# Binarised depthwise 3x3 convolution with group norm: whole-pixel loads over 128 partitions, and channel halves worked in left and right sides

## What was changed

The tile `pixels` replaces the three slots. It has 128 partitions and, for each side (left and right 56 columns, plus one column of the neighbour side, copied by ScalarE), three places for a half of the channels. A load brings 28 columns of both channel halves, 256 channels of a pixel side by side, into two neighbouring places, and takes 128 rows, of which the last 16 are the next image's first and are not used (the last image takes 112). Stores still take one half of the channels and 112 rows. An image is worked as first half left, first half right, second half left, second half right, in 32 steps of 16 channels on 56 columns; each sum, sign and matmul instruction covers 56 or 57 columns, so there are twice as many, and the adds stay as many. The bands are rebuilt for each image, because both halves of an image now follow each other. Loads of the next image's left side are issued after the current image's first half, left side, has been added and stored; the second half of an image is stored after its last add.

The diff, cut:

```diff
-UNITS = HALVES * IMAGES
-SLOTS = 3
+SIDES = 2
+SW = W // SIDES
 ...
+PC = PAIR * GC
+HALF_STEPS = SIDES * PAIRS
+STEPS = HALVES * HALF_STEPS
 ...
-        slots = sb("slots", [H, SLOTS, W, HC], F32)
+        pixels = sb("pixels", [FULL, SIDES, SW + 1, 3, HC], F32)
 ...
+            def load(i, j):
+                rows = FULL if i < IMAGES - 1 else H
+                side, cols = chunk(j)
+                low = 0 if i % 2 else 1
+                sp.dma_start(pixels[0:rows, side, cols, low:low + 2, :],
+                             x_rows[i * H:i * H + rows, j * CW:(j + 1) * CW, :].rearrange(
+                                 "r w (t c) -> r w t c", t=HALVES)).then_inc(loaded[side], 16)
+
+            def store(i, j, at, half, stored):
+                side, cols = chunk(j)
+                sp.dma_start(out_rows[i * H:(i + 1) * H, j * CW:(j + 1) * CW,
+                                      half * HC:(half + 1) * HC],
+                             pixels[0:H, side, cols, at, :]).then_inc(stored[j], 16)
+
+            def store_second(i):
+                sp.wait_ge(added, STEPS * (i + 1))
+                for j in range(CHUNKS):
+                    store(i, j, second(i % 2), 1 - i % 2, second_stored)
 ...
+            for i in range(IMAGES):
+                if i:
+                    store_second(i - 1)
+                for side in range(SIDES):
+                    sp.wait_ge(added, STEPS * i + PAIRS * (side + 1))
+                    here = range(side * 2, side * 2 + 2)
+                    for j in here:
+                        store(i, j, FIRST, i % 2, first_stored)
+                    if i + 1 < IMAGES:
+                        for j in here:
+                            sp.wait_ge(first_stored[j], 16 * (i + 1))
+                            if i:
+                                sp.wait_ge(second_stored[j], 16 * i)
+                            load(i + 1, j)
+            store_second(IMAGES - 1)
 ...
+            def channel(sums_to, moving, g, c, side):
+                for dw in (1, 0, 2):
+                    at = g * GROUP_BYTES + (dw * GC + c) * H
+                    lo = max(0, 1 - dw - side)
+                    hi = min(SW, SW + 2 - dw - side)
+                    off = dw - 1 + side
+                    product = nc.tensor.matmul(sums_to[:, lo:hi], bands[:, at:at + FULL],
+                                               moving[:, lo + off:hi + off],
+                                               start=dw == 1, stop=dw == 2)
+                return product
 ...
+            def image(i, odd):
+                dve.wait_ge(edge_saved, SIDES * (i + 1))
+                for s in range(LEAD):
+                    sign(i, s, odd)
+                for s in range(STEPS):
+                    if s + LEAD < STEPS:
+                        sign(i, s + LEAD, odd)
+                    ahead = s + 1 - HALF_STEPS
+                    if s == HALF_STEPS:
+                        for g in range(PAIR):
+                            build(1 - odd, g)
+                    if 0 < ahead < PAIRS:
+                        for g in range(ahead * PAIR, (ahead + 1) * PAIR):
+                            build(1 - odd, g)
+                    add(i, s, odd)
```

More of the change, by code:

```diff
@@ L20 @@
 GROUPS = HC // GC
-UNITS = HALVES * IMAGES
-SLOTS = 3
+SIDES = 2
+SW = W // SIDES
 CHUNKS = 4
 CW = W // CHUNKS
-FIRST_CHUNKS = 1
-STORE_LEAD = 1
 PAIR = 2
 PAIRS = GROUPS // PAIR
-MEAN_LEAD = 2
+PC = PAIR * GC
+HALF_STEPS = SIDES * PAIRS
+STEPS = HALVES * HALF_STEPS
+SUMS = SIDES * HALVES * GROUPS
+MEANS = HALVES * PAIRS
 LEAD = 2
 SIGN_BUFS = 4
+SIGN_BYTES = PC * (SW + 1)
 CONV_BUFS = 3
@@ L35 @@
 GROUP_BYTES = MATS * H + FULL - H
-PERIOD = 8
+PERIOD = 4
+FIRST = 1
 def conv_preact(nc: bass.Bass, x: bass.AP, kern: bass.AP, out: bass.AP):
     kern_rows = kern.rearrange("a b c m -> a (b c m)")
+    x_rows = x.rearrange("b h w c -> (b h) w c")
+    out_rows = out.rearrange("b h w c -> (b h) w c")
     TC = TAPS * C
@@ L48, in sem @@
             return ctx.enter_context(nc.semaphore(name))
-        slots = sb("slots", [H, SLOTS, W, HC], F32)
+        pixels = sb("pixels", [FULL, SIDES, SW + 1, 3, HC], F32)
         bands = sb("bands", [H, GROUPS * GROUP_BYTES], FP8)
         pattern = sb("pattern", [H, C // GC, MATS, PERIOD], FP8)
-        signs = sb("signs", [H, SIGN_BUFS, QUADS, W + 2, QC], FP8)
-        stats = sb("stats", [H, SLOTS, GROUPS], F32)
-        unread = sb("unread", [H, 2, W, GC], U8)
+        signs = sb("signs", [H, SIGN_BUFS, SIGN_BYTES], FP8)
+        sums = sb("sums", [H, SIDES, HALVES, GROUPS], F32)
+        means = sb("means", [H, HALVES, GROUPS], F32)
+        unread = sb("unread", [H, 2, SW, GC], U8)
         averager = sb("averager", [H, H], F32)
@@ L58, in conv_preact @@
         mask = sb("mask", [H, H], U8)
-        conv = [ctx.enter_context(nc.psum_tensor(f"conv{i}", [FULL, GC, FULL], F32))
+        conv = [ctx.enter_context(nc.psum_tensor(f"conv{i}", [FULL, GC * FULL], F32))
                 for i in range(CONV_BUFS)]
@@ L63, in conv_preact @@
                     for q in range(2)]
-        loaded = [sem(f"loaded{s}") for s in range(SLOTS)]
-        stored = [[sem(f"stored{s}_{j}") for j in range(CHUNKS)] for s in range(SLOTS)]
+        loaded = [sem(f"loaded{s}") for s in range(SIDES)]
+        first_stored = [sem(f"first_stored{j}") for j in range(CHUNKS)]
+        second_stored = [sem(f"second_stored{j}") for j in range(CHUNKS)]
         taps_cleared = sem("taps_cleared")
@@ L69, in conv_preact @@
         averager_ready = sem("averager_ready")
-        borders_ready = sem("borders_ready")
         mask_step = sem("mask_step")
@@ L74, in conv_preact @@
         bands_ready = sem("bands_ready")
+        edge_saved = sem("edge_saved")
         sums_ready = sem("sums_ready")
@@ L87, in conv_preact, with second, side_signs @@
         PW = PERIOD // 4
-        block = ctx.enter_context(nc.Block())
[L91 to L97, removed]
+        def second(odd):
+            return 0 if odd else 2
+        def side_signs(s):
+            return signs[:, s % SIGN_BUFS, :].rearrange("p (q w c) -> p q w c", q=PC // QC, c=QC)
@@ L99, in _, with columns, place @@
+        def columns(side):
+            return slice(side, side + SW)
+        def place(half, odd):
+            return FIRST if half == 0 else second(odd)
+        block = ctx.enter_context(nc.Block())
         @block.sync
         def _(sp):
[L101 to L121, removed]
+            def chunk(j):
+                side = j // 2
+                return side, slice(side + j % 2 * CW, side + (j % 2 + 1) * CW)
@@ L124, in _ @@
+            def store_second(i):
+                sp.wait_ge(added, STEPS * (i + 1))
+                for j in range(CHUNKS):
+                    store(i, j, second(i % 2), 1 - i % 2, second_stored)
+            load(0, 0)
             sp.wait_ge(taps_cleared, 2)
@@ L134, in _ @@
                                  ).then_inc(taps_loaded, 16)
[L135 to L147, removed]
+            for j in range(1, CHUNKS):
+                load(0, j)
+            for i in range(IMAGES):
[13 more added lines that the diff above has]
+            store_second(IMAGES - 1)
+            for j in range(CHUNKS):
+                sp.wait_ge(first_stored[j], 16 * IMAGES)
+                sp.wait_ge(second_stored[j], 16 * IMAGES)
         @block.gpsimd
@@ L164, in _ @@
             nc.gpsimd.tensor_copy(mask[:, :], in_band[:, :]).then_inc(mask_step, 1)
-            for b in range(SIGN_BUFS):
-                nc.gpsimd.memset(signs[:, b, :, 0, :], 0.0)
-                nc.gpsimd.memset(signs[:, b, :, W + 1, :], 0.0).then_inc(borders_ready, 1)
         @block.scalar
         def _(act):
[L172 to L176, removed]
@@ L178, in unit_sums, with side_sums @@
-            def unit_sums(u, slot, round_, after_first=True):
-                act.wait_ge(loaded[slot], 16 * CHUNKS * (round_ + 1))
+            def side_sums(i, side, k, at, after_first):
                 for g in range(GROUPS):
-                    if after_first or g >= 2:
-                        act.wait_ge(sums_ready, u * GROUPS + g - 1)
+                    n = k * GROUPS + g
+                    if after_first or n >= 2:
+                        act.wait_ge(sums_ready, i * SUMS + n - 1)
@@ L183, in unit_sums @@
                     nc.scalar.activation(unread[:, g % 2, :, :],
[L184 to L193, removed]
@@ L194, in _ @@
-            for u in range(UNITS // SLOTS * SLOTS, UNITS):
-                unit_sums(u, u % SLOTS, u // SLOTS)
+                                         pixels[0:H, side, columns(side), at,
+                                                g * GC:(g + 1) * GC],
+                                         ACT.Copy,
+                                         accum_out=sums[:, side, k % HALVES, g:g + 1]
+                                         ).then_inc(sums_ready, 1)
+                    if side == SIDES - 1 and g % PAIR == PAIR - 1:
```

(129 more changed lines are left out.)

## What the kernel has to compute

```python
def _gn(v, G=32, eps=1e-5):
    B_, H_, W_, C_ = v.shape
    g = v.reshape(B_, H_, W_, G, C_ // G)
    m = jnp.mean(g, axis=(1, 2, 4), keepdims=True)
    s = jnp.var(g, axis=(1, 2, 4), keepdims=True)
    return ((g - m) / jnp.sqrt(s + eps)).reshape(v.shape)

# conv: xq = where(v >= 0, 1, -1); kq = the same of the 3x3x256x1 kernel;
# depthwise (feature_group_count=256), stride 1, padding SAME
x = x + conv(_gn(x), L0_conv_kernel)
```

## Where the time went without the edit

| | before |
|---|---|
| median of 3 runs | 1511.78 us (1507.36 to 1519.43) |
| profiled execution, time | 1511.64 us |
| profiled execution, span | 1509.9 us |
| mean granted TensorE clock | 0.758 of full speed |
| VectorE busy | 867.1 us (57%) |
| TensorE matmul busy | 828.4 us (55%) |
| ScalarE busy | 530.1 us (35%) |
| DMA, mean over the span | 274 GB/s, 9 tenths or more in each of 40 slices |

### Its profile

The page is one execution under the profiler, slowest core; times in us unless marked ns, Lnnn a source line. Parts: engine busy times, 40 slices in busy tenths (PEclk is TensorE's granted clock), DMA queues, the critical chain, the costliest instruction groups (busy, mean ns, idle before and its releaser), DMA issues.

```text
span 1509.9 us, 32179 instructions
## 1 busy us (share of the span) xinstructions
PE 828.4 (55%) x12800; PEld 797.3 (53%) x12800; DVE 867.1 (57%) x1062; ACT 530.1 (35%) x1281; POOL 4.2 (0%) x18
## 2 busy tenths in 40 slices
PE   0794466536565644764455656447653656464570
PEld 0784366536465544664455646447653556463570
DVE  6894466436664645664656636556643666264670
ACT  0562334413343323343233424224441334243340
POOL 1000000000000000000000000000000000000000
PEclk9996778757876777786678858777866787577885
DMA  9999999999999999999999999999999999999999
GB/s 224 237 264 277 279 264 282 280 282 283 270 291 278 274 275 282 277 290 272 276 279 270 291 273 290 284 268 282 285 282 274 281 264 279 268 271 276 282 268 250
DMA packets 807521, 414.20 MB, mean 274 GB/s; under 512 B 4236, under 2 KB 807052, under 8 KB 807388
## 3 DMA queue, kind: packets, MB, share of 16 engines
q1 hardware_dynamic: 807388, 412.09, 110.4%
HBM read 206.55 MB, written 205.52 MB: 273 GB/s over the span
## 4 chain that ended last, share of the span: by engine, by line
DMA 55%; SPq 32%; PE 5%; issue 3%; DVE 2%; ACT 0%; DVEq 0%; ACTq 0%
DMA out_dram<-slots 52%; SPq L102 20%; SPq L106 12%; PE conv L231 4%; DMA slots<-x_dram 4%; DVE slots L291 1%; DVE signs L280 1%; SPq L132 1%; ACT unread L183 0%; PE averages L209 0%; DVE bands L249 0%; SPq L140 0%; DVEq L43 0%; SPq L111 0%; ACT stats L175 0%
## 5 line engine op out<-in xcount | busy, mean ns | idle before, releaser
L231 PE MATMUL conv<-signs,bands 112*128 112x112 fp8e4 x12288 | 792.8, 228 | 63.7 <-issue 36.9
L231 PEld LDWEIGHTS conv<-signs,bands 112*128 112x128 fp8e4 x12288 | 749.2, 106 | 87.5 <-issue 76.3
L183 ACT ACTIVATE unread<-slots 112x896 uint8<-112x896 f32 x512 | 481.7, 942 | 576.0 <-DMA slots<-x_dram 576.0
L280 DVE TENSOR_SCALAR signs<-slots,stats 112x896 fp8e4<-112x896 f32 x512 | 348.6, 681 | 493.1 <-ACT stats L175 492.8
L291 DVE TENSOR_TENSOR slots<-slots,conv 112x896 f32<-112x896 f32 x512 | 554.0, 1082 | 97.5 <-PE conv L231 96.8
L209 PE MATMUL averages<-stats,averager 112*112 112x2 f32 x512 | 92.5, 250 | 576.4 <-ACT unread L183 542.1
L209 PEld LDWEIGHTS averages<-stats,averager 112*112 112x112 f32 x512 | 81.7, 204 | 583.5 <-ACT unread L183 510.1
L175 ACT COPY stats<-averages 112x2 f32<-112x2 f32 x256 | 41.0, 160 | 356.1 <-PE averages L209 356.1
L183 ACT ACTIVATION_READ_ACCUMULATOR unread<-slots 112x1 f32 x512 | 95.8, 187 | 0.0
L273 DVE TENSOR_TENSOR bands<-mask,pattern 112x672 uint32<-112x672 uint32 x32 | 25.9, 850 | 0.0
L252 DVE TENSOR_SCALAR bands<-bands 112x6144 f32<-112x6144 f32 x1 | 3.4, 3360 | 10.7 <-DMA bands<-kern_dram 10.7
(11 more groups left out here) (5 smaller groups left out, 0.5 us busy)
## 6 DMA issues: line engine op xcount, KB each, us to landing
slots<-x_dram SPq DMA_DIRECT2D x128, 1568.0 KB, 14.3
out_dram<-slots SPq DMA_DIRECT2D x128, 1568.0 KB, 14.3
bands<-kern_dram SPq DMA_DIRECT2D x6, 126.0 KB
bands<-kern_dram SPq DMA_DIRECT2D x2, 84.0 KB
bands<-kern_dram SPq DMA_DIRECT2D x2, 42.0 KB
```

The lines of the kernel that those rows point to most:

```text
L183: nc.scalar.activation(unread[:, g % 2, :, :], slots[:, slot, :, g * GC:(g + 1) * GC], ACT.Copy, accum_out=stats[:, slot, g:g + 1]).then_i ...
L231: product = nc.tensor.matmul(sums_to[:, c, 0:W], bands[:, at:at + FULL], signs[:, g % SIGN_BUFS, c // QC, dw:dw + W, c % QC], start=dw == ...
L280: nc.vector.tensor_scalar(signs[:, g % SIGN_BUFS, :, 1:W + 1, :], slots[:, slot, :, g * GC:(g + 1) * GC].rearrange("p w (q c) -> p q w c", ...
```

## Measured

Change in run time: +8.8%.

| | before | after |
|---|---|---|
| median | 1509.57 us (1503.26 to 1519.43, 4 runs) | 1643.13 us (1639.94 to 1645.82, 4 runs) |
| ratio of after to before | | 1.088, 95% interval 1.081 to 1.094 |
| profiled execution, span | 1509.9 us | 1643.3 us |

The kernel became 9% slower. First the page of the kernel after, as in the earlier trace rows: the clock and the transfers in 40 slices, the packets, the queue, the chain that ended last, and the groups of the convolution, adds, signs and band builds.

A forecast was written before the change was run, and what follows sets the result against it. The prediction took transfers to bound the kernel: 15 cycles of about 86 us (1290 us), about 50 us ahead, about 80 and 23 us behind, sum 1443 us. It predicted 1440 us, 8 times in 10 between 1365 and 1525.

The forecast's parts named there:

- an image would need 85 us of them: Transfers per image: 47 us of stores plus 38 us of loads, 85 us, against 94 us before.
- a 1 KB packet: Load packets: about 228,000 of 1 KB, taken at 43 ns each between 30 and 60 ns, 613 us in all.
- a cycle would be 86 us: Per image: the next image's loads end as this one's work does, about 86 us, 15 times, 1290 us.
- The work of an image: TensorE's work per image: 81 to 84 us if the 55 ns stays whole, as much as the transfers.
- a floor of 55 ns: TensorE, per weight load and matmul: part of the 55 ns looks like a floor that 56 columns may not shorten.
- VectorE, band builds included: VectorE per image: signs, adds and 16 band builds of 0.85 us need about 73 us, below the transfers' 85.
- The ends: Outside the cycles: taps and first load about 50 us ahead; last work about 80 us and store 23 us behind.
- The strongest way to the other side: Loads: 1 KB packet at 58 ns, 99 us of transfers per image, about 1630 us; slower by over 1% had 0.16.
- The matmul floor above 60 ns: TensorE's matmuls: a floor above 60 ns would have an effect similar to the dearer packet's, about 1630 us.

## Afterwards

### Why the prediction was wrong

**The main cause.** The kernel took 1643.13 us against 1509.57 before, because the new order puts compute between the transfers. After an image's right side lands, no store of that image may leave until the eight steps of its first half, left side (16 channels on 56 columns each), are done, and the next load may not start until that store has landed. For that time the queue held only the stores of the previous image's second half, 12.8 MB / 2 at 285 GB/s, 22.5 us. The eight steps ended 28 us after the landing, and the DMA stood nearly still for 8 us of every image (53 GB/s from 656 to 664 us). Making just these steps lighter, with one tap instead of three in them, took 57 us off the time; leaving out the sums and averages in front of and between all steps took 109 us off, with the same transfers, and hardly anything was left of the standstill (272 GB/s at its place). In the first image, which has no earlier stores to send, the DMA moved 2 GB/s for 28 us, and the next landing still came after 97.8 us, as in the others. The kernel before kept three independent slots, and SyncE waited for computed data 10.5 us in all.

By what an image took, the loss has two parts. An image took 92.9 us before and 98.6 after: 15 times, 85 us. The other 48 us lie in the ends, where nothing overlaps the work: 165 us of the time after lie ahead of the first landing and behind the last, against 116 us that 15 x 92.9 leaves before.

**That the transfers bound it, and an image would need 85 us of them: right.** With loads alone (684 to 696 us) the DMA moved 350 GB/s, so 14.7 MB are 42 us and a 1 KB packet is 47 ns (I had taken 43). Stores ran at 280 to 286 GB/s (645 to 655 us), about 45 us. Together 87 us. Before, both directions mixed took 92.9 us per image (28 units between two like points of the queue, 1300.8 us). The gain was real, 6 us an image, and it needed both parts of the load: with 112 rows the kernel took 1776.65 us, with 512 B packets 1770.47 us.

**That a cycle would be 86 us: the step that failed.** The sum took 85 us of transfers and up to 84 us of work per image and let the larger stand, as if either could always run. They form a chain: landing, eight steps, store, load, and in the same way on the right side. A cycle measured 98.6 us: 87 of transfers, 8 to 9 of standstill, and the rest in smaller gaps, such as between a store's landing and the load that waits for it. 12.6 us too few, 15 times, is 189 us of the 203 us by which the forecast missed. I had the pieces: eight steps with TensorE at 2.5 to 2.6 us each, plus the first sums, come to about 23 us against 22.5 us of stores, so there was no slack left for anything.

The work of an image was mis-sized as well, at 81 to 84 us; from landing to last add it took 89 to 99 us. That it still ended just before the next landing, as forecast, is luck: both were longer than forecast. It did not set the cycle: with the band builds left out, 12 us of VectorE's work per image, the cycle fell from 98.6 to 98.0 us.

**That a matmul might keep a floor of 55 ns: wrong at full clock, and it did not matter.** At full clock 48 pairs of weight load and matmul on 56 columns took 1.37 us, counted from the end of the averages before them, 28.5 ns each. But the eight steps that mattered ran at a granted clock of 0.50, 1.2 GHz, after TensorE had idled 7.5 us: 48 in 2.26 us counted in the same way, 47 ns each, which is 56 columns at that clock, and 0.71 us of averages behind every one. A step took 2.96 us there and 1.95 us at full clock. So with their averages these steps were no faster than the floor would have made them, for another reason. By the Trainium skill (TensorE: Matmul & The Clock Gate, "Wait — 56ns, not 53.3ns?"), starts come no closer than about 25 ns however few the columns, and a half-clock matmul takes its columns at 1.2 GHz; the 28.5 and 47 ns of this case agree.

**That VectorE, band builds included, stays below the transfers at 73 us an image: right.** It was busy 1131.0 us, 71 us an image. Without the band builds the kernel took 1626.37 us; the cycle went from 98.6 to 98.0 us, and most of the gain was in the last image, which nothing covers.

**The ends: 50 us ahead, right; 80 us of work and 23 us of stores behind, measured 115 together.** Nothing covers the last image's work, and without the band builds this end took 99 us.

**The strongest way to the other side** was named as a 1 KB packet at nearly twice the price, with 1630 us. The time came close to that number, but its mechanism did not occur: the packet cost 47 ns, not 58. The matmul floor above 60 ns, named beside it, did not occur either.

**What stays open.** How much of the standstill the low clock alone makes was not shown: 56 extra matmuls before these steps did not keep the clock up during them and cost 34 us. Idle time before the landing is not the whole reason for the low clock: in that run TensorE was busy up to 1150.8 us, after a landing at 1149.7, and the clock still fell from 1.00 to 0.50. No kernel was run that keeps all the work and issues the transfers in another order, so that the standstill can be removed is not shown. Such a kernel would hardly have been faster than the one before: less 15 times 8 us, 1643 us would be about 1520, an estimate. With the means left out, which also took work away, it still took 1533.67 us, 160 us of it ahead of the first landing and behind the last.

### What to carry to other kernels

When a kernel is bound by transfers, write its cycle as a chain from a landing to the next one, and check at each wait how many microseconds of other transfers are in the queue to cover it; two sums compared with each other do not show this. Add the ends that nothing overlaps, before and after. A more efficient load can cost more than it brings when it must wait for more computed results at once. Price a group of work that stands between a landing and the next store from rows of its own kind at the clock that they were granted: with averages between them, the steps here ran at half clock in every image whose clock was recorded, also where the engine had been busy up to them.

### What the runs showed of the hardware

- The number of rows of a load matters beyond its bytes, and together with the packet size. Loads alone, from 20 to 40 us: 512 B x 112 rows 247 GB/s, 512 B x 128 rows 290, 1 KB x 112 rows 221, 1 KB x 128 rows 348. In this stretch a load of 112 rows gained nothing from packets twice as long; later in the kernel it ran at 259 GB/s. In whole kernels with 1 KB packets, 112 rows took 1776.65 us and 128 rows 1643.13. The Trainium skill (SBUF — State Buffer, "The DMA setup-cost knee") tells to use 128 partitions for transfers that bound a kernel, and the runs agree: 290 against 247 GB/s, and 348 against 221. The Trainium skill (SBUF — State Buffer, "Door 1: The DMA port swizzle") makes the rate hang on how many of the 16 ports the partitions reach; by its table rows 0 to 111 reach all 16, so that count alone would not tell the 221 from the 348 GB/s. Why 112 rows are slow with 1 KB packets was not settled.
- TensorE sat busy through the stretch from 645 to 660 us and was still granted 0.50; the full clock came at about 663.7 us, within a stretch of three steps without averages between them (659.8 to 665.5), and then stayed for 20 us with averages between the steps again. In the run with the extra matmuls the clock fell from 1.00 to 0.50 between 1153 and 1156 us, at the first averages and steps of an image, while TensorE stood no longer than 1.4 us.
- In the run with 56 extra matmuls per image TensorE stood 5.1 us, and once 6.6 us (before 854.0), at places where the profile shows no wait ("issue"). In the kernel after, such time before the convolution's matmuls is 99.5 us in all, against 36.9 us before; without the band builds it is 193.6 us. Its cause was not tested.
